# A state-space layer's decay mask: differences on GpSimd from a broadcast row, in place of rank-two matmuls

### What is the reference?

```python
dt_p = jax.nn.softplus(dt + dt_bias)
A = -jnp.exp(A_log)
dA = jnp.exp(dt_p * A)
dtx = dt_p[..., None] * x

def step(state, inp):
    dA_t, dtx_t, B_t, C_t = inp
    state = state * dA_t[..., None, None] + dtx_t[..., None] * B_t[:, :, None, :]
    y_t = jnp.einsum('bhpn,bhn->bhp', state, C_t)
    return (state, y_t)
```

### Which lines change?

L is laid out head by head in DRAM (one row of 128 values a head and chunk). For each unit one DMA reads the 1,024 values of its 8 heads and writes them to all 128 partitions (512 KB), into one of two buffers. L[s] is also loaded as a column table, once a group. A new step D, 1.5 list units ahead of A, runs on GpSimd: eight operations of 128x128 f32, each subtracting a head's column and taking the minimum with zero, in place. ScalarE's exponential reads the result. TensorE's sixteen matmuls a unit, VectorE's two minimum operations a unit, and the bf16 halves of L are gone.

```diff
+    lt_sp = dint("lt_sp", NCH * 64, 128, F32)
...
+    def ls_col(g, c, j):
+
+        return f32v(O_LS[g % 2] + (c * 8 + j) * 4, 1)
...
+    lt = [f32v(o, 1024) for o in O_LT]
...
+        steps += [(t - 1.5, 1, ("D", u)), (t, 1, ("A", u)), (t + 1, 1, ("B", u)), (t + 2, 1, ("C", u)), (t + 4, 1, ("X", u)),
...
+        steps.append((t - 7 if u else t_tab + 26, 1, ("lt", u)))
...
+            elif kind == "F":
+                k, = n
+                e.wait_ge(v_ltm, k + 1)
+                if k == 2:
+                    e.wait_ge(d_zero, 16)
+                e.dma_start(bass.AP(lt_sp, k * 4 * 8192, [[128, 64], [8192, 4], [1, 128]]),
+                            lt_st[k]).then_inc(d_ltm, 16)
+            elif kind == "lt":
+                u, = n
+                g, c = u // NCH, u % NCH
+                if u == 0:
+                    e.wait_ge(d_ltm, 16 * (NCH // 4))
+                if u >= 2:
+                    e.wait_ge(AA.sem, AA.at(u - 2, "e1"))
+                e.dma_start(lt[u % 2], bass.AP(lt_sp, c * 8192 + g * 1024, [[0, 128], [1, 1024]])).then_inc(
+                    d_lt[u % 2], 16)
...
+                e.dma_start(f32v(O_LS[g % 2], GW), rows(tab_sp, 8 * GW, 4 * 128, 128, g * GW, GW)).then_inc(
+                    d_ls[g % 2], 16)
...
                 e.matmul(PT[0:128, 320:448], xbc(kb, 4, xo, 128), xbc(kb, 5, xo, 128),
-                         start=True, stop=True).then_inc(PA.sem, 1)
-                for jb in range(2):
-                    if u > 0:
-                        e.wait_ge(VA.sem, VA.at(u - 1, f"min{jb}"))
-                    for j4 in range(4):
-                        h = g * 8 + jb * 4 + j4
-                        o = (PSC, PSD)[jb][0:128, j4 * 128:(j4 + 1) * 128]
-                        e.matmul(o, head_col(O_ID2, h), hl(c), start=True, stop=False)
-                        mm = e.matmul(o, hl(c), head_col(O_NID2, h), start=False, stop=True)
-                    mm.then_inc(PA.sem, 1)
...
-                    e.wait_ge(VA.sem, VA.at(u, f"min{jb}"))
+                    e.wait_ge(g_dif, 2 * u + jb + 1)
                     if u > 0:
                         e.wait_ge(VA.sem, VA.at(u - 1, f"scm{jb}"))
-                    e.activation(m_w[jb], dm_w[jb], AF.Exp).then_inc(AA.sem, 1)
+                    e.activation(m_w[jb], lt[u % 2][:, jb * 512:(jb + 1) * 512], AF.Exp).then_inc(AA.sem, 1)
...
-            elif kind == "A":
-                u, = n
-                if u == 0:
-                    e.wait_ge(d_tst, 64)
-                for jb in range(2):
-                    e.wait_ge(PA.sem, PA.at(u, f"m{jb}"))
-                    if u > 0:
-                        e.wait_ge(AA.sem, AA.at(u - 1, f"e{jb}"))
-                    e.tensor_scalar(dm_w[jb], (PSC, PSD)[jb][:, 0:512], 0.0, None, ALU.min).then_inc(VA.sem, 1)
...
+            elif kind == "D":
+                u, = n
+                g, c = u // NCH, u % NCH
+                if u == 0:
+                    e.wait_ge(d_tst, 80)
+                if c == 0:
+                    e.wait_ge(d_ls[g % 2], 16 * (g // 2 + 1))
+                e.wait_ge(d_lt[u % 2], 16 * (u // 2 + 1))
+                for j in range(8):
+                    dif = e.tensor_scalar(lt[u % 2][:, j * 128:(j + 1) * 128], lt[u % 2][:, j * 128:(j + 1) * 128],
+                                          ls_col(g, c, j), 0.0, ALU.subtract, ALU.min)
+                    if j % 4 == 3:
+                        dif.then_inc(g_dif, 1)
```

More of the change, by code:

```diff
@@ L16 @@
 O_PH = 147456
-O_HL = O_PH
+O_LT = (O_PH, O_PH + 39552)
 O_TAB = O_PH + 4096
@@ L27 @@
 O_YXD = O_PH + 35456
-O_DM = O_PH + 39552
 O_MW = O_PH + 43648
@@ L34 @@
 O_STM = O_PH + 56448
+O_LS = (O_PH + 58880 + 528, O_PH + 64704)
 O_C = O_PH + 58880
@@ L96, in build_mamba @@
     hbc_sp = dint("hbc_sp", CONV, HP, BF16)
-    tab_sp = dint("tab_sp", 4 * 128, 8 * GW, F32)
+    tab_sp = dint("tab_sp", 5 * 128, 8 * GW, F32)
+    lt_sp = dint("lt_sp", NCH * 64, 128, F32)
     gate_sp = dint("gate_sp", II, L, BF16)
@@ L140, in build_mamba @@
     epsc = f32v(O_C + 2400, 1)
-    O_ID2, O_NID2 = O_C + 2432, O_C + 2560
     cw_s = f32v(O_C + 2688, 192)
@@ L144, in build_mamba @@
     nw_s = f32v(O_C + 3648, 32)
-    O_NEGA, O_DTB, O_DREP = O_STM, O_STM + 256, O_C + 3776
-    O_XDT = O_C + 4032
+    O_NEGA, O_DTB, O_DREP = O_STM, O_STM + 256, O_C + 2432
+    O_XDT = O_C + 3776
     crow = [f32v(O_XBC + 28672 + 256 * i, n, 0, 1) for i, n in enumerate((64, 64, 64, 4))]
@@ L164, in build_mamba @@
     O_A2 = O_T[7] + 4096
-    t_a2 = f32v(O_A2, 512)
+    t_a2 = f32v(O_A2, 256)
+    lt_st = [f32v((O_LT[0], O_HBC)[k // 2] + k % 2 * 2048, 512, 0, 64) for k in range(4)]
     zero = bfv(O_HBC, 192)
@@ L202, in build_mamba @@
     yxd = [f32v(O_YXD + 2048 * i, 512) for i in range(2)]
-    dm_w = [f32v(O_DM + 2048 * i, 512) for i in range(2)]
+    lt = [f32v(o, 1024) for o in O_LT]
     m_w = [bfv(O_MW + 1024 * i, 512) for i in range(2)]
@@ L259, in build_mamba @@
     d_tab = [sem(f"d_tab{i}") for i in range(2)]
+    d_ls = [sem(f"d_ls{i}") for i in range(2)]
     d_hb = [sem(f"d_hb{i}") for i in range(2)]
@@ L281, in build_mamba @@
     AB = Steps(sem("a_tab"), "abs exp ln eL eS ed")
-    p_tab, p_lfm, v_hl, v_a2 = sem("p_tab"), sem("p_lfm"), sem("v_hl"), sem("v_a2")
+    p_tab, p_lfm, v_ltm, v_a2 = sem("p_tab"), sem("p_lfm"), sem("v_ltm"), sem("v_a2")
+    d_ltm, g_dif = sem("d_ltm"), sem("g_dif")
+    d_lt = [sem(f"d_lt{i}") for i in range(2)]
     a_tap, v_conv, a_conv = sem("a_tap"), sem("v_conv"), sem("a_conv")
-    PA = Steps(sem("p_a"), "tr m0 m1")
-    VA = Steps(sem("v_a"), "min0 min1 scg scm0 scm1")
+    p_tr = sem("p_tr")
+    VA = Steps(sem("v_a"), "scg scm0 scm1")
     AA = Steps(sem("a_a"), "xtm e0 e1")
@@ L362, in build_mamba @@
         g, c = u // NCH, u % NCH
-        steps += [(t, 1, ("A", u)), (t + 1, 1, ("B", u)), (t + 2, 1, ("C", u)), (t + 4, 1, ("X", u)),
+        steps += [(t - 1.5, 1, ("D", u)), (t, 1, ("A", u)), (t + 1, 1, ("B", u)), (t + 2, 1, ("C", u)), (t + 4, 1, ("X", u)),
                   (t + 5, 1, ("Y", u)), (t + 6, 1, ("Z", u)), (t + 7, 1, ("S", u)), (t + 8, 1, ("R", u)),
@@ L490, in sync_prog @@
                 e.wait_ge(AB.sem, AB.at(0, "ed"))
-                for q, t in enumerate((t_dtp, t_eL, t_eS, t_s1)):
+                for q, t in enumerate((t_dtp, t_eL, t_eS, t_s1, t_L)):
                     e.dma_start(rows(tab_sp, 8 * GW, q * 128, 128, 0, 8 * GW), t).then_inc(d_tst, 16)
+            elif kind == "F":
[14 more added lines that the diff above has]
+                    d_lt[u % 2], 16)
             elif kind == "tab":
@@ L502, in sync_prog @@
                                 d_tab[g % 2], 16)
+                if g == 0:
+                    e.wait_ge(v_cst, 7)
+                elif g >= 2:
+                    e.wait_ge(g_dif, 2 * (g - 1) * NCH)
+                e.dma_start(f32v(O_LS[g % 2], GW), rows(tab_sp, 8 * GW, 4 * 128, 128, g * GW, GW)).then_inc(
+                    d_ls[g % 2], 16)
             elif kind == "hb":
@@ L613, in pe_prog @@
             e.wait_ge(d_row[i], 16)
-            e.wait_ge(v_cst, 7 + i)
+            e.wait_ge(v_cst, 3 + i)
             n = csrc[i][1]
             e.matmul(PSG[0:128, 0:n], onesrow, crow[i], start=True, stop=True).then_inc(p_cst, 1)
-        e.wait_ge(v_cst, 11)
+        e.wait_ge(v_cst, 7)
         e.wait_ge(d_wdt, 16)
@@ L656, in pe_prog @@
                 for q in range(4):
-                    mm = e.matmul(PSF[0:128, q * 128:(q + 1) * 128], t_a2[:, q * 128:(q + 1) * 128], triu,
+                    mm = e.matmul(PSF[0:64, q * 128:(q + 1) * 128], t_a2[:, q * 64:(q + 1) * 64], triu,
                                   start=True, stop=True)
@@ L664, in pe_prog @@
                 if u == 0:
-                    e.wait_ge(v_hl, NCH // 4)
+                    e.wait_ge(v_ltm, NCH // 4)
                     e.wait_ge(VB.sem, VB.at(0, "S"))
@@ L673, in pe_prog @@
                 e.matmul(PT[0:128, 320:448], xbc(kb, 4, xo, 128), xbc(kb, 5, xo, 128),
-                         start=True, stop=True).then_inc(PA.sem, 1)
-                for jb in range(2):
-                    if u > 0:
-                        e.wait_ge(VA.sem, VA.at(u - 1, f"min{jb}"))
-                    for j4 in range(4):
-                        h = g * 8 + jb * 4 + j4
-                        o = (PSC, PSD)[jb][0:128, j4 * 128:(j4 + 1) * 128]
-                        e.matmul(o, head_col(O_ID2, h), hl(c), start=True, stop=False)
-                        mm = e.matmul(o, hl(c), head_col(O_NID2, h), start=False, stop=True)
-                    mm.then_inc(PA.sem, 1)
+                         start=True, stop=True).then_inc(p_tr, 1)
             elif kind == "Y":
@@ L820, in act_prog @@
                     e.wait_ge(GA.sem, GA.at(u - 2, "dtxs"))
-                e.wait_ge(PA.sem, PA.at(u, "tr"))
+                e.wait_ge(p_tr, u + 1)
                 e.copy(xbtm[r], PB[:, 0:640]).then_inc(AA.sem, 1)
@@ L897, in dve_prog @@
         e.tensor_copy(id128b, cst[:, 128:256]).then_inc(v_cst, 1)
```

(5 more changed lines are left out.)

### What did one profiled run look like?

One profiled execution on the slowest core, in us unless ns is written; L12 is line 12 of the kernel. 1 busy time (PEld: TensorE's weight loads), 2 busy tenths in 40 slices (PEclk: granted clock), 3 DMA queues, 4 the chain that ended last, 5 costly groups with the idle time before them and its releaser, 6 DMA issues.

```text
span 4598.4 us, 72318 instructions; the slowest of 8 cores (4577.4 to 4598.4 us)
## 1 busy us (share of the span) xinstructions
PE 4371.2 (95%) x22962; PEld 2065.6 (45%) x23412; DVE 2325.8 (51%) x3493; ACT 1464.2 (32%) x2589; POOL 1703.7 (37%) x1617
## 2 busy tenths in 40 slices
PE   5999999999999999999999689999999999998896
PEld 2445544444444454444444234444444444433342
DVE  0156666767667767676675254433332333233344
ACT  0035455555554555555543121112121111100000
POOL 6014343443443434434433311114441444234455
PEclk9999999999999999999999899999999999999998
DMA  9645665665665565655533978758784767477786
GB/s 130 102 99 104 107 104 99 112 107 97 111 105 108 101 108 103 105 105 106 103 72 66 198 178 196 204 169 247 227 249 147 233 221 230 160 222 246 246 250 201
DMA packets 407023, 698.68 MB, mean 152 GB/s; under 512 B 121176, under 2 KB 256472, under 8 KB 373848
## 3 DMA queue, kind: packets, MB, share of 16 engines
q1 hardware_dynamic: 293656, 399.30, 31.1%
q0 software_dynamic: 48480, 177.26, 26.6%
q10 hardware_dynamic: 64512, 117.47, 7.3%
HBM read 667.66 MB, written 245.42 MB: 199 GB/s over the span
## 4 chain that ended last, share of the span: by engine, by line
PE 47%; DVE 16%; ACT 15%; issue 9%; DMA 4%; POOL 4%; SPq 3%; DVEq 1%; ACTq 1%; another core or an unknown queue 0%; POOLq 0%
PE PS L723 35%; PE PS L632 9%; DVE AR L976 9%; ACT L813 3%; ACT L838 3%; POOL AR L1214 3%; SPq L469 2%; ACT AR L773 2%; ACT AR L836 2%; DMA AR<-wu_bf 2%; DVE AR L1019 2%; DVE AR L1016 2%; DVE AR L1007 1%; ACT AR L822 1%; DMA AR<-xt 1%
## 5 line engine op out<-in xcount | busy, mean ns | idle before, releaser
L632 PE MATMUL PS<-AR 128*128 128x512 bf16 x9960 | 2213.6, 380 | 72.9 <-DMA AR<-xt 58.2
L723 PE MATMUL PS<-AR 128*128 128x512 bf16 x8022 | 1811.7, 383 | 58.6 <-DVE AR L1042 33.3
L632 PEld LDWEIGHTS PS<-AR 128*128 128x128 bf16 x10240 | 998.2, 98 | 1229.7 <-issue 79.7
L723 PEld LDWEIGHTS PS<-AR 128*128 128x128 bf16 x8192 | 795.3, 98 | 1040.2 <-issue 122.7
L976 DVE SCALAR_TENSOR_TENSOR AR<-AR 128x256 f32<-128x256 bf16 x1152 | 715.0, 628 | 181.1 <-ACT AR L773 97.4
L1242 POOL TENSOR_TENSOR AR<-AR 128x512 f32<-128x512 f32 x248 | 366.3, 1477 | 1187.4 <-ACT AR L873 1187.4
L1073 DVE TENSOR_TENSOR AR<-PS,AR 128x512 f32<-128x512 f32 x256 | 177.1, 692 | 1119.3 <-PE PS L723 1097.3
L873 ACT ACTIVATE AR<-AR 128x512 f32<-128x512 f32 x256 | 161.3, 630 | 1275.4 <-DVE AR L1073 1275.3
L1214 POOL TENSOR_TENSOR AR<-AR 128x512 f32<-128x512 f32 x128 | 162.3, 1268 | 834.4 <-DVE AR L1019 834.4
L914 DVE CAST AR<-PS 128x512 bf16<-128x512 f32 x320 | 218.4, 682 | 272.9 <-PE PS L632 272.8
L1185 POOL TENSOR_TENSOR AR<-AR 128x512 bf16<-128x512 bf16 x128 | 133.5, 1043 | 512.9 <-ACT AR L822 512.9
(11 more groups left out here) (121 smaller groups left out, 2934.6 us busy)
## 6 DMA issues: line engine op xcount, KB each, us to landing
AR<-wu_bf SPq DMA_DIRECT2D x96, 1024.0 KB, 6.2
AR<-win_t POOLq DMA_DIRECT2D x80, 1024.0 KB, 11.1
AR<-wo_bf SPq DMA_DIRECT2D x64, 1024.0 KB, 6.9
wo_bf<-wout_t POOLq DMA_DIRECT2D x32, 1024.0 KB, 17.9
wu_bf<-wup_t POOLq DMA_DIRECT2D x32, 1024.0 KB, 17.9
AR<-xt SPq DMA_DIRECT2D x128, 256.0 KB, 5.2
r_sp<-AR ACTq DMA_DIRECT2D x128, 256.0 KB, 5.5
AR<-r_sp SPq DMA_DIRECT2D x128, 256.0 KB, 6.3
```

Source lines behind the costliest of these rows:

```text
L632: mm = e.matmul(ps[0:128, 0:TT], wtile(i)[:, dc * 128:(dc + 1) * 128], xsl(it, dc), start=(dc == 0), stop=(dc == 31))
L723: mm = e.matmul(ps[0:128, 0:TT], w[:, dc * 128:(dc + 1) * 128], ysl(tt, dc), start=(dc == 0 and mat == 0), stop=(dc == 31))
```

### What were the times without the change?

| quantity | value |
|---|---|
| time, two runs | 4610.34 and 5135.34 us |
| the profiled execution: its own time | 4599.91 us |
| the profiled execution: span of its slowest core | 4598.4 us |
| TensorE matmul busy | 4371.2 us, 95% |
| VectorE / ScalarE / GpSimd busy | 2325.8 / 1464.2 / 1703.7 us |
| mean ns of one 128x512 product on GpSimd, bf16 / f32 (lines 1185 / 1214) | 1043 / 1268 |
| 256 KB load of xt, issue to landing | 5.2 us |
| 1,024 KB weight load (win_t), issue to landing | 11.1 us |

### Faster or slower?

New time over old: 1.0556, so slower.

The kernel became slower: 4,890 us median of 11 runs (lowest 4849.57), against 4,657 us median of 10 before (lowest 4596.33). The ratio is 1.0556, 95% interval 1.0516 to 1.0596; in some executions the cores of one die or of both run at a lower clock, and ratios and compared cores leave these out. The profiled execution took 4849.57 us, its slowest core 4848.0 us.

What follows compares the result with a forecast made beforehand. The prediction took TensorE to bound the recurrence: 4,605 us less 114 for the removed matmuls, plus about 5 for units where the transfer or GpSimd comes late, gave 4,496 us, range 4,465 to 4,560.

Steps and rivals of the forecast that it cites:

- TensorE sets the pace, so time taken out of its stream comes off the end.: In the recurrence, about 300 to 2,400 us: TensorE, busy 395.9 of 400 us, bounds the time, so removed matmuls shorten it.
- Sixteen matmuls take 0.89 us a unit, 114 us.: TensorE's sixteen removed 128-column matmuls a unit, 55 ns each, were to save 114 us over 128 units.
- 0.3 to 0.5 us for each GpSimd operation.: Each of the eight added 128x128 GpSimd operations a unit was estimated at this cost, 2.4 to 4 us for all eight.
- Up to 6.9 us on GpSimd costs TensorE nothing.: GpSimd's idle 3.9 us, plus 3.0 us before TensorE's update reads the second product, would hide the eight operations.
- The broadcast lands in time.: The added 512 KB broadcast a unit, issued about 10 us ahead of its use, was expected in time with little loss.
- The rival: Each GpSimd operation costs 1.22 us, eight overrun the slack by 2.9 us, kernel about 4,860 us; slower by over 2%: 0.09.

### Why was the prediction wrong?

The change was forecast to gain 114 us (4,496 us, range 4,465 to 4,560); it lost 5.56% (interval 5.16 to 5.96).

**The main cause**: the eight subtract-and-minimum operations that GpSimd runs in each unit. Without them, with the broadcast and all else kept (the mask then leaves out the subtraction and the minimum), the kernel took 1.005 of the time before instead of 1.056. They cost the time mainly by two effects. They delay the second half of the mask: the exponential waits 106 us for the last of them. And GpSimd's scaling products now follow straight behind them, just when VectorE wants its second mask product (the mask times C.B). VectorE gets no turn beside them, and the product takes up to 4.8 us instead of at most 1.4. TensorE waits 241 us for that product. That the second effect is real is shown by the product with one input moved to PSUM: it took 0.69 us every time. That it cannot be had back so simply is shown by the same run, which was still 4.0% slower than before, as the hold went to the convolution. Letting VectorE go first, by one added wait ahead of GpSimd's second scaling product, brought the unit (8 heads, 128 tokens; there are 128) from 19.2 to 18.2 us; moving the differences to a place where GpSimd idles brought the ratio to 1.024. Many of the waits also cost clock: after one of 2.4 us, the next 3.6 us were granted 0.53, and the mean over the recurrence fell from 1.00 to 0.96. After two waits of 3.0 and 3.2 us it stayed at 1.00.

**"TensorE sets the pace, so time taken out of its stream comes off the end."** This step failed, and would have sunk the gain alone. TensorE's 395.9 busy us of 400 were true, but a loop of VectorE (mask products, convolution, output sums), GpSimd (sum) and ScalarE (normalisation, the next unit's exponentials) took 17.06 us a unit beside TensorE's 17.2. TensorE, busy all the time, hardly waited for anything, and so gave no sign of the second limit. Its units started 17.43 us apart, so taking 0.89 us from each could give at most the distance to the loop, 17.43 - 17.06, some 0.4 us (an estimate from one unit). The runs showed it from both sides. With neither matmuls nor differences the kernel gained nothing, and TensorE waited for VectorE's product in most units. With ScalarE's normalisation of a unit moved behind the next unit's exponentials, which opens the loop, the kernel before gained only 0.4%, and its chain of waits became TensorE alone.

**"Sixteen matmuls take 0.89 us a unit, 114 us."** The size was right. With neither differences nor matmuls and the loop opened, TensorE's undisturbed units came every 16.54 us instead of 17.43, 0.89 us less. No run had all of it: that kernel's lowest time was 39 us under the kernel before, and late broadcasts held its chain for a quarter of the stretch.

**"0.3 to 0.5 us for each GpSimd operation."** Mis-sized: 0.71 us, 5.54 us a unit and not 2.4 to 4. A quarter of the columns of a 1.04 to 1.27 us product does not take a quarter of the time.

**"Up to 6.9 us on GpSimd costs TensorE nothing."** This failed outright: 5.54 us was under it, and TensorE waited 2.1 us a unit. The slack was measured to the scaled x that the state's update matmul reads. It left out that the mask's second half now waits for GpSimd, and what GpSimd's products, now later, do to a neighbour on another engine. Before, both gave way a little: VectorE's mask products had a mean of 950 ns and GpSimd's second scaling product 1,221 ns. Now GpSimd's takes 1,052 ns and VectorE's second has a median of 3,970. GpSimd's products followed one another without a gap in both kernels; why VectorE gets no turn between them now was not found. One difference is that GpSimd used to wait for ScalarE's copy ahead of the row and now comes to it straight from the subtractions.

**"The broadcast lands in time."** It held in the changed kernel: one wait of 7.8 us in 2,000 us. It did not hold where units were shorter: in the two variants without differences 10 and 51 units waited for it, and 30 did where differences and broadcast were moved earlier.

**The rival**, 4,860 us if each GpSimd operation costs 1.22 us, named nearly the measured time (lowest 4,850) but not the way to it; that it came close was luck. The operations cost 0.71 us, and GpSimd was busy only 12 of 19 us a unit.

On the hold itself, the Trainium skill, page "SBUF — State Buffer", section "Who interferes with whom", states that a VectorE instruction with two SBUF inputs contends with a GpSimd instruction that reads SBUF, and that the one issued second waits for the first. The trace agrees in part. The mask product was held beside GpSimd's scaling products, and took 676 to 690 ns in every instance once one input lay in PSUM. In two points it differs, and the measurement decides. In the unit read from the timeline the product was held through three consecutive GpSimd instructions, 2.88 us, not through one. And beside GpSimd's subtract-and-minimum, which reads SBUF too, it was hardly held: 0.42 to 0.57 us in the 101 units where the first product started inside one of them.

### What carries over to other kernels?

An engine that is 99% busy is not proof that it alone limits: follow the chain of waits over one period, and measure the loop that avoids the full engine, for its distance from the period is all that a cut can bring. Count slack for an added operation not only to its own reader but for each operation that it shifts, and ask which VectorE operation with two SBUF inputs will then run beside it. If GpSimd has several operations ready in a row, a wait that lets a critical VectorE operation go first can pay for itself: here it made the changed kernel about 3% faster.

### What did the runs show of the hardware?

- Subtract-and-minimum with a per-partition scalar on GpSimd, 128x128 f32: 707 ns, 744 ns where it overlapped the convolution. A cast of 128x512 takes 616 ns: per column about 5.5 ns against 1.2.
- VectorE's 128x512 bf16 product, both inputs in SBUF: 0.41 us at best, 0.42 to 0.57 us when it started inside one of GpSimd's subtract-and-minimum operations (changed kernel, 101 units), up to 4.8 us while GpSimd ran four of its own products back to back. With one input f32 in PSUM: 676 to 690 ns, whatever GpSimd did.
- Removing the hold from one operation moved it to the next of its kind: the convolution step's mean went from 544 to 785 ns. In the changed kernel such a step took 468 to 488 ns when it started while GpSimd ran nothing. In the kernel before the change its mean was 628 ns, so it was held there already.
- A 512 KB broadcast of one 4 KB row to 128 partitions landed in 5.7 us (median of the run) in the changed kernel, 7.1 and 7.7 in the two variants without differences.
